# Attention weights of a graph layer: the rounding to their high part moves from VectorE to ScalarE

**Profiler page.** The page is one execution under the profiler, slowest core; times in us unless marked ns, Lnnn a source line. Parts: engine busy times, 40 slices in busy tenths (PEclk is TensorE's granted clock), DMA queues, the critical chain, the costliest instruction groups (busy, mean ns, idle before and its releaser), DMA issues.

```text
span 240.5 us, 3307 instructions; the slowest of 8 cores (239.6 to 240.5 us)
## 1 busy us (share of the span) xinstructions
PE 212.6 (88%) x1168; PEld 186.0 (77%) x1168; DVE 175.1 (73%) x375; ACT 109.2 (45%) x199; POOL 111.3 (46%) x115
## 2 busy tenths in 40 slices
PE   6899958999899979999999899997999889989610
PEld 2488946899788968898888788896888879989500
DVE  2546694449853996359769996369769996999894
ACT  4545613440435514350465167462465449532652
POOL 2005099354311723152429683054429264796662
PEclk9799999999999999999999999999999999999985
DMA  5998820000135002240222006400220090300042
GB/s 131 280 276 271 326 86 7 0 3 1 42 82 142 0 8 77 55 126 0 58 72 94 0 0 143 122 0 0 60 74 0 5 254 14 125 3 0 0 163 99
DMA packets 13665, 19.23 MB, mean 80 GB/s; under 512 B 1744, under 2 KB 11728, under 8 KB 13648
## 3 DMA queue, kind: packets, MB, share of 16 engines
q1 hardware_dynamic: 13648, 19.01, 27.3%
HBM read 12.72 MB, written 3.15 MB: 66 GB/s over the span
## 4 chain that ended last, share of the span: by engine, by line
PE 38%; DVE 30%; POOL 9%; issue 8%; DMA 6%; SPq 4%; ACT 3%; POOLq 0%; DVEq 0%
PE ps_g L411 11%; PE ps_g L413 11%; PE ps_g L412 11%; DMA adj_nat<-adj_pair 6%; DVE y L875 4%; DVE den L854 3%; DVE z_t L883 2%; POOL sd L1143 2%; DVE y L912 2%; DVE stat_o L920 2%; DVE g_lo L761 2%; POOL h_lo L1127 2%; DVE y L890 2%; DVE y L898 2%; ACT g_hi L602 2%
## 5 line engine op out<-in xcount | busy, mean ns | idle before, releaser
L761 DVE TENSOR_TENSOR g_lo<-ps_g,g_hi 128x512 fp32r<-128x512 f32 (+1 forms) x54 | 34.0, 629 | 43.9 <-ACT g_hi L602 43.8
L411 PE MATMUL ps_g<-h_hi,ws_hi 128*128 128x512 f32 (+1 forms) x144 | 52.9, 367 | 1.6 <-POOL h_lo L1127 1.6
L412 PE MATMUL ps_g<-h_lo,ws_hi 128*128 128x512 f32 (+1 forms) x144 | 52.6, 365 | 0.0
L413 PE MATMUL ps_g<-h_hi,ws_lo 128*128 128x512 f32 (+1 forms) x144 | 52.5, 365 | 0.0
L602 ACT ACTIVATE g_hi<-ps_g 128x512 fp32r<-128x512 f32 (+1 forms) x54 | 29.6, 547 | 42.6 <-PE ps_g L413 38.8
L1132 POOL TENSOR_TENSOR lin_lo<-lin,lin_hi 128x384 fp32r<-128x384 f32 x30 | 29.5, 994 | 38.3 <-ACT lin_hi L612 38.3
L1127 POOL TENSOR_TENSOR h_lo<-h,h_hi 128x512 fp32r<-128x512 f32 x21 | 28.9, 1381 | 34.2 <-ACT h_hi L571 34.2
L411 PEld LDWEIGHTS ps_g<-h_hi,ws_hi 128*128 128x128 f32 x144 | 27.1, 188 | 6.3 <-POOL h_lo L1127 2.8
L612 ACT ACTIVATE lin_hi<-lin 128x384 fp32r<-128x384 f32 x31 | 15.7, 522 | 33.6 <-DVE lin L772 33.6
L413 PEld LDWEIGHTS ps_g<-h_hi,ws_lo 128*128 128x128 f32 x144 | 27.1, 188 | 4.6
L411 PE MATMUL ps_u<-g_hi,h_hi 128*128 128x256 f32 x96 | 27.3, 285 | 3.7 <-DVE g_lo L761 3.7
(11 more groups left out here) (105 smaller groups left out, 457.8 us busy)
## 6 DMA issues: line engine op xcount, KB each, us to landing
h<-z_t SPq DMA_DIRECT2D x64, 48.0 KB, 1.9
h<-x_t SPq DMA_DIRECT2D x3, 768.0 KB, 8.4
x_res<-x_nat SPq DMA_DIRECT2D x3, 768.0 KB, 7.3
out<-y SPq DMA_DIRECT2D x3, 768.0 KB, 3.9
y<-w_lin_t SPq DMA_DIRECT2D x2, 576.0 KB, 7.6
masks<-adj_pair SPq DMA_DIRECT2D x4, 256.0 KB, 4.6
adj_nat<-adj_pair SPq DMA_DIRECT2D x4, 256.0 KB, 6.0
h<-x_t SPq DMA_DIRECT2D x3, 256.0 KB, 4.8
```

Of the source, the lines that this page charges most:

```text
L411: pe.matmul(out_ap, a_hi, b_hi, start=first, stop=False)
L412: pe.matmul(out_ap, a_hi, b_lo, start=False, stop=False)
L413: return pe.matmul(out_ap, a_lo, b_hi, start=False, stop=last)
L761: nc.vector.tensor_tensor(g_lo[at], group_bank(u, k, bs), g_hi[at].bitcast(fp32), ALU.subtract).then_inc(g_lo_done, 1)
```

**Starting point.**

| | before |
|---|---|
| time, median of 3 runs | 242.72 us (242.25 to 243.71) |
| span of the profiled execution | 240.5 us (cores 239.6 to 240.5) |
| TensorE matmul busy | 212.6 us, 88% |
| VectorE busy | 175.1 us, 73%, 375 instructions |
| ScalarE busy | 109.2 us, 45%, 199 instructions |
| GpSimd busy | 111.3 us, 46%, 115 instructions |
| chain that ended last, by engine | PE 38%, DVE 30%, POOL 9%, issue 8%, DMA 6% |
| rounding of the weights (L816, DVE) | 10 instructions, 0.214 / 0.896 / 1.391 us (shortest, median, longest) |
| low part of the weights (L822, DVE) | 10 instructions, 0.277 / 0.692 / 1.657 us |

**Computes.**

```python
for l in range(2):                                  # 128 graphs, 128 nodes, H = 384
    u_left  = h @ (h @ W_left[l].T).T  / sqrt(H)
    u_right = h @ (h @ W_right[l].T).T / sqrt(H)
    u = u_left * triu(adj, 0) + u_right * triu(adj, 1).T
    e = exp(u) * adj
    attention = e / (e.sum(axis=2) + 1e-10)
    h_lin = h @ W_lin[l].T + b_lin[l]
    ctx = attention @ h_lin
    h = relu((ctx - mean) / (std + 1e-3) * ln_a[l] + ln_b[l])
out = layernorm(x + h)
```

**Change tried.** The copy that rounds the masked exponentials to `p_hi` is issued by ScalarE, directly behind the exponential, and no longer by VectorE. ScalarE waits for VectorE's multiplication by the adjacency ahead of it, and VectorE's subtraction that gives `p_lo` waits for ScalarE's copy. The wait for the context products that read the old contents now stands on both engines.

```diff
+            def attention_high(u, i):           # in the ScalarE block
+                bs, n = soft_parts(u)[i], u % 2
+                part = slice(bs.start, bs.stop)
+                if i == 0 and u >= 2:
+                    act.wait_ge(ctx_done, QB * (u - 1))
+                act.wait_ge(p_full_done, soft_count(u, i))
+                nc.scalar.activation(p_hi[n][:, part, :], score[:, part, :], ACT.Copy).then_inc(p_hi_done, 1)
...
                 exponentials(u, 0)
+                attention_high(u, 0)
                 linear_high(u, 1)
...
             exponentials(LAST, 0)
+            attention_high(LAST, 0)
             for k in range(NG, 2 * NG):
...
             exponentials(LAST, 1)
             exponentials(LAST, 2)
+            attention_high(LAST, 1)
+            attention_high(LAST, 2)
             relu_out(1)
             linear_high(LAST, 3)
...
-            def attention_high(u, i):           # in the VectorE block
+            def attention_low(u, i):
                 bs, n = soft_parts(u)[i], u % 2
                 part = slice(bs.start, bs.stop)
                 if i == 0 and u >= 2:
                     dve.wait_ge(ctx_done, QB * (u - 1))
-                dve.wait_ge(p_full_done, soft_count(u, i))
-                nc.vector.tensor_copy(p_hi[n][:, part, :], score[:, part, :]).then_inc(p_hi_done, 1)
-
-            def attention_low(u, i):
-                bs, n = soft_parts(u)[i], u % 2
-                part = slice(bs.start, bs.stop)
                 dve.wait_ge(p_hi_done, soft_count(u, i))
                 nc.vector.tensor_tensor(p_lo[n][:, part, :], score[:, part, :], p_hi[n][:, part, :].bitcast(fp32),
                                         ALU.subtract).then_inc(p_lo_done, 1)
```

More of the change, by code:

```diff
@@ L1018, in _ @@
                     output_bias(v, 0)
-                attention_high(u, 0)
                 attention_low(u, 0)
@@ L1087, in _ @@
             attention(u, 2)
-            attention_high(u, 1)
-            attention_high(u, 2)
             attention_low(u, 1)
```

**Outcome.** New time over old: 0.9925, so faster.

The changed kernel takes 240.69 us (median of 6 runs, 240.22 to 241.63) where the kernel before, run beside it, takes 242.49 us. The ratio is 0.9925, with a 95% interval of 0.990 to 0.995: 1.8 us faster (242.49 x 0.0075), within 1.2 to 2.4 us. One of the six runs of the kernel before took 257.27 us, in a slower state; it stands in the median, and the ratios leave such runs out.

The account below looks back on a forecast made before the run. The prediction took TensorE, 88% busy, to bound most of the kernel. Its terms, 0.7 + 0.3 + 0.15 = 1.15 us off 242.72 us, gave about 241.6 us, with a range of 240.3 to 243.1 us.

Parts of the forecast that it names:

- Ordinary units count nothing: Ordinary units: VectorE gains some 0.2 us, but TensorE has 4 us of side products queued, so nothing is counted.
- The delay of the second projection's high part: Ordinary unit: ScalarE's copy delays rounding the second projection by about 1.5 us; GpSimd's part slips into its idle time.
- The last but one unit, predicted to gain 0.7 us: Unit before the last: subtraction starts some 0.4 us earlier, GpSimd idle; 0.7 us off TensorE's 1.05 us wait.
- The first part of the last unit, predicted to gain 0.15 us: Last unit, first part: about 0.3 us gained on VectorE, half of which reaches the end, counted as 0.15 us.
- The last two parts, predicted to gain 0.3 us: Last unit: two weight parts, rounded in 1.02 us, ready 0.5 us sooner on ScalarE, less 0.2 us given back.
- given back by the later rounding of the last projection: Last unit: later ScalarE work, a relu and a projection rounded after the weight parts, gives back 0.2 us.
- The way to the other side: Eight units: ScalarE blocked on masking delays parts 0.6 us each, a quarter reaching TensorE; last unit 0.5 us more; about 244.0 us.

**Why the prediction was right in direction and range, and too small in size.**

**The main cause.** The change made the kernel 1.8 us faster (ratio 0.9925, interval 0.990 to 0.995). It did so almost wholly in the last two of the eight units (a unit is four graphs in one layer), and the largest share comes from VectorE instructions that no longer run into GpSimd's: the low part (the subtraction that gives `p_lo`) of the last but one unit (1.66 to 0.69 us), a residual addition in the last (1.40 to 0.80 us), and, as read from the trace, the second of the last two roundings (0.89 us on VectorE, where the first took 0.21 us). The steps between the exponentials, which mark the units, are 2.1 us shorter there; 0.60 us of it is the residual addition and 0.38 us the low part, together about half; with the last roundings (0.55 us, read from the trace) it is about 1.5 us. With the rounding left on VectorE and only GpSimd's bias subtraction taken out of the last unit, that addition took 0.55 us, and the step between the last unit's exponentials fell from 13.66 to 12.85 us; the change gives 12.77 us. The forecast of 241.6 us was 1.1 us below the time before, and its range of 240.3 to 243.1 us held that time too, so a result inside the range says little about the mechanism.

**Ordinary units count nothing: right.** The prediction expected VectorE to trade its 0.91 us rounding for a wait and keep 0.2 us, which TensorE, with side products queued, doesn't notice. It took the 0.91 us for the price of the rounding on VectorE. About half of it was a wait for GpSimd: in the last but one unit, where no GpSimd instruction stood ahead of it, VectorE rounded this shape in 0.42 us, and ScalarE takes 0.63 us. The low part does come 0.2 us earlier, and the five steps from the second to the seventh unit sum to 132.71 us before and 132.74 us after. With the change in those units alone the ratio was 0.9981 (0.9959 to 1.0002). The delay of the second projection's high part, predicted at 1.5 us, is 1.6 us (from 0.5 to 2.1 us after the exponential) and costs nothing, as predicted.

**The last but one unit, predicted to gain 0.7 us: right, and by the reason given.** The step from its exponential to the next fell by 0.65 us. The prediction had taken the saving from two things: a start 0.4 us earlier, and a GpSimd that waits for the delayed projection. The start was 0.3 us earlier against the exponential (2.20 us after it, before 2.48 us), and that alone is not enough. When ScalarE rounded the projection first and then the weights, VectorE started the low part just as early against the exponential (2.2 us after it), but GpSimd's subtraction stood beside it once more: it took 1.68 us, TensorE waited 0.87 us, and 0.38 of the 0.65 us was lost. The Trainium skill, page "SBUF — State Buffer", section "Who interferes with whom", names this rule: a VectorE instruction with two SBUF inputs contends with a GpSimd instruction that reads SBUF. Its section "Summary: rules for kernel authors" adds that the second one to issue is blocked until the first has finished. The trace agrees: the low part, which takes 0.69 us alone, ended 0.55 us after GpSimd's subtraction did, both in the kernel before (197.12 and 197.67 us) and with the exchanged order (197.32 and 197.87 us).

**The first part of the last unit, predicted to gain 0.15 us: this is the step that failed, with 0.89 us measured.** The prediction said that VectorE would be 0.3 us ahead and that half would reach the end. VectorE was 0.3 us ahead (the low part starts 1.50 us after the exponential, before 1.79 us), and the step was 0.89 us shorter. The term was mis-sized because it moved only the instruction and its wait, and left the lengths of the following ones as they were. The residual addition behind it was 1.40 us long, and an addition of the same shape and line takes 0.54 us elsewhere in the trace. It started 0.02 us after GpSimd's 1.00 us subtraction of the bias. Starting 0.3 us sooner against the exponential, it came before the bias subtraction and waited only for the end of the GpSimd instruction ahead of that: it took 0.80 us, and now the bias subtraction is the longer one (1.33 us). The chain behind this addition has two normalisation parts on GpSimd and ScalarE before TensorE's last scores, so the 0.6 us reached the end. The two terms give 0.29 + 0.60 = 0.89 us, the whole of the measured step, so the 0.3 us arrived in full too, where the prediction let half of it through.

**The last two parts, predicted to gain 0.3 us: low, and the saving is again a wait for GpSimd.** The prediction took the 1.02 us of the two roundings as VectorE's price and put 0.5 us less on ScalarE. The measured stretch from the last exponentials to ScalarE's last instructions fell by 0.55 us (10.18 to 9.63 us). The low parts end 1.68 us after the exponentials where it was 2.36 us, 0.7 us sooner against an expected 0.5 us. Of this, 0.2 us was to be given back by the later rounding of the last projection. That rounding is later by 0.33 us against the exponential, but its low part, on VectorE, still starts 0.57 us sooner, since before VectorE came to it late: the amount given back is about 0.1 us. The 1.02 us was made of a first rounding of 0.21 us and, slightly overlapping it, a second one of the same shape of 0.89 us, which began 0.06 us behind a GpSimd addition of 0.86 us. An estimate from these rows: with both at 0.21 us VectorE would have started the low parts 0.7 us sooner, at 1.2 us after the exponentials, and they start at 1.19 us in the changed kernel. By this estimate the gain is here that ScalarE's rounding didn't wait for GpSimd, and that GpSimd's addition comes later (1.85 us after the exponentials, before 1.01 us). No run took this GpSimd addition away on its own, so this part is read from the traces and not tested.

**The way to the other side.** The prediction named a ScalarE queue that blocks on VectorE's masking and hands 0.6 us on in each unit. ScalarE does wait for it, 7.2 us in nine waits, in time that it had to spare: the waits of the changed kernel (us in total, times, longest) are

```profile
ACT p_hi L630 <- DVE score L820: 7.2, 9, 1.0
...
DVE p_lo L828 <- ACT p_hi L630: 4.8, 7, 0.8
```

and no step of a unit grew by more than 0.02 us.

**The size of the miss.** The terms of the prediction sum to 1.15 us; of the 0.94 us that the last two units gained beyond it (2.09 - 1.15), 0.74 us is the term of the last unit's first part (0.89 - 0.15), and 0.25 us that of its last two parts (0.55 - 0.3).

**What to carry to other kernels.**

When an instruction is longer in one place of the trace than elsewhere with the same shape, look at what GpSimd does in that moment before pricing a change. In each such place looked at here the extra time was a collision, and a shift of 0.3 to 0.4 us between the two engines was enough to shorten or remove it. The time of the moved instruction itself can hold such a wait, as the 0.91 us did here against 0.42 us undisturbed. Price a moved instruction by the new neighbours of everything behind it, and not by its own length. Moving work between two engines that wait for each other left here 0.2 us of the 0.91 us; such work pays where it is the last thing waited for (here the last two units), and a variant with the move at one place alone shows that in one run.

**What the runs showed of the hardware that was not expected.**

- A collision with GpSimd is not in proportion to the VectorE instruction's size. A `SCALAR_TENSOR_TENSOR` on 128x4 elements took 0.83 us beside a GpSimd subtraction and 0.15 to 0.16 us without (last but one unit). It ended at 195.64 us, GpSimd's at 195.61 us.
- The one that came second paid in this pair: the residual addition (0.55 us alone) took 1.40 us when GpSimd's bias subtraction had started 0.02 us ahead of it; when it came before that subtraction, and only the last 0.4 us of another GpSimd instruction stood in its way, it took 0.80 us and the bias subtraction 1.33 us in place of 1.00 us.
- A delay can be a gain. With 0.5 us of extra work in ScalarE's queue GpSimd started its two subtractions 0.4 us later against the normalisations, and four normalisations on VectorE fell from 4.21 to 3.22 us; the whole unit became 0.98 us shorter, on the kernel before and on the changed one alike.
- On a tile of 128x512 from SBUF to SBUF the rounding took 0.63 us on ScalarE every time, beside GpSimd or not. On VectorE it was between 0.42 us (the last but one unit) and 1.39 us (the first unit, beside GpSimd's subtractions), with 0.91 us in the ordinary unit, beside a GpSimd subtraction that started 0.5 us before it.
